# Receptance's shifted term on TensorE, bisection by levels, tanh gates, and ScalarE for x1's layer norm

**Trace summary.** The page is one execution under the profiler, slowest core; times in us unless marked ns, Lnnn a source line. Parts: engine busy times, 40 slices in busy tenths (PEclk is TensorE's granted clock), DMA queues, the critical chain, the costliest instruction groups (busy, mean ns, idle before and its releaser), DMA issues.

```text
span 276.6 us, 2953 instructions
## 1 busy us (share of the span) xinstructions
PE 189.2 (68%) x781; PEld 112.4 (41%) x781; DVE 212.8 (77%) x620; ACT 177.9 (64%) x284; POOL 149.2 (54%) x146
## 2 busy tenths in 40 slices
PE   2995867776700143654893859993799999999910
PEld 2872423323200042512671726653347475444410
DVE  3956899999999999699999953999379797757220
ACT  2362649686708900587798299985299899996210
POOL 8135996414130004778687878888865826300730
PEclk9997995997975555555899599998699999999985
DMA  6801469830000000111132324122323314430690
GB/s 177 233 0 56 115 152 238 261 153 0 0 0 0 2 0 11 40 30 40 40 31 40 39 50 41 41 22 38 39 30 28 28 9 39 40 38 0 76 142 9
DMA packets 28532, 16.12 MB, mean 58 GB/s; under 512 B 7446, under 2 KB 27718, under 8 KB 28486
## 3 DMA queue, kind: packets, MB, share of 16 engines
q0 software_dynamic: 9856, 6.43, 18.3%
q1 hardware_dynamic: 18230, 9.51, 12.3%
q10 hardware_dynamic: 432, 0.01, 0.1%
HBM read 9.52 MB, written 8.52 MB: 65 GB/s over the span
## 4 chain that ended last, share of the span: by engine, by line
PE 32%; DVE 23%; POOL 16%; issue 12%; ACT 9%; DMA 2%; DVEq 1%; ACTq 0%
POOL out L460 10%; PE mv_ps L1209 7%; POOL gath L452 5%; PE mm L1199 4%; PE mm L1038 3%; DVE cand L783 3%; PE mv_ps L1133 3%; PE moe L1177 2%; DVE st L851 2%; PE moe L1168 2%; DVE xtok L900 2%; PE small L1199 2%; DVE st L790 2%; DVE hit L766 2%; DMA brow<-in_br 2%
## 5 line engine op out<-in xcount | busy, mean ns | idle before, releaser
L460 POOL DMA_INDIRECT out<-xtok,idx x32 | 54.0, 1689 | 20.9 <-issue 8.5
L452 POOL DMA_INDIRECT gath<-xn_rows,idx x32 | 40.9, 1279 | 38.1 <-DVE idx L914 28.1
L1168 PE MATMUL moe<-xtok,wup 128*128 128x512 f32 (+1 forms) x48 | 27.8, 693 | 11.1 <-ACT htok L595 6.0
L1209 PE MATMUL mv_ps<-vb,wcp 128*128 128x512 f32 x64 | 28.8, 592 | 0.0
L993 DVE TENSOR_TENSOR vb<-mm,kd 128x512 f32<-128x512 f32 x22 | 15.1, 689 | 15.5 <-PE mm L1199 15.2
L1177 PE MATMUL moe<-wdn,htok 128*128 128x128 f32 (+1 forms) x192 | 26.2, 299 | 0.0
L1177 PEld LDWEIGHTS moe<-wdn,htok 128*128 128x128 f32 (+1 forms) x192 | 25.4, 214 | 1.7 <-issue 1.0
L428 POOL TENSOR_TENSOR rb<-rb,gath 128x512 f32<-128x512 f32 x8 | 11.6, 1454 | 22.0 <-ACT rb L527 21.7
L486 POOL DMA_DIRECT2D out<-ca x8 | 10.3, 1488 | 23.1 <-ACT ca L647 20.9
L420 POOL TENSOR_SCALAR htok<-xtok,negm,rs 128x128 f32<-128x128 f32 x32 | 14.8, 485 | 12.9 <-DVE nb L730 8.3
L1199 PE MATMUL mm<-rb,wcm 128*128 128x512 f32 x44 | 21.2, 592 | 0.0
(11 more groups left out here) (192 smaller groups left out, 495.1 us busy)
## 6 DMA issues: line engine op xcount, KB each, us to landing
xtok<-in_x SPq DMA_DIRECT2D x8, 256.0 KB, 5.3
xn_rows<-htok SPq DMA_DIRECT2D x4, 512.0 KB, 3.4
out<-ca POOLq DMA_DIRECT2D x8, 256.0 KB, 4.8
wdn<-in_W_down SPq DMA_DIRECT2D x2, 512.0 KB
wup<-in_W_up SPq DMA_DIRECT2D x1, 682.0 KB
gath<-xn_rows,idx POOLq DMA_INDIRECT x32, 2.5
out<-xtok,idx POOLq DMA_INDIRECT x32, 3.3
wdn<-in_W_down SPq DMA_DIRECT2D x1, 340.0 KB
```

The lines of the kernel that those rows point to most:

```text
L452: g.indirect_dma_start(out=gath[:, e, k, :], out_offset=None, in_=xn_rows[:, :], in_offset=bass.IndirectOffsetOnAxis(ap=idx[:, e * NG + k: ...
L460: g.indirect_dma_start(out=out_rows, out_offset=bass.IndirectOffsetOnAxis(ap=idx[:, e * NG + k:e * NG + k + 1], axis=0), in_=yo[:, s, k, : ...
L1168: t.matmul(moe[j % 2][0:fj, :], wup[:, e // EG, P * j:P * j + fj], xg[:, e % 2, :], start=True, stop=True).then_inc(up_psum, 1)
L1209: last = t.matmul(mv_ps[:, :], wcp[:, j, :], rel[:, b % 2, j, :], start=(j == 0), stop=(j == NJ - 1))
```

**Starting point.**

| | us |
|---|---|
| median of three runs | 279.01 (276.77 to 279.16) |
| the profiled execution | 278.5 |
| its span in the trace | 276.6 |
| VectorE busy | 212.8 (77%) |
| TensorE busy | 189.2 (68%) |
| ScalarE busy | 177.9 (64%) |
| GpSimd busy | 149.2 (54%) |

**Computes.**

```python
xn = layernorm(x)                                  # x: (8, 512, 128)
# RWKV block on xn
kvr = layernorm(xn, g1, b1) @ W_tm                 # k, v, r
k, v, r = mixed with the row before by tmk, tmv, tmr
r = sigmoid(r * tmr + xn_prev * (1 - tmr))
y = wkv(time_decay, time_first, k, v)              # recurrence over 512 rows, log-sum-exp state
x1 = xn + r * y
xp = x1 shifted by one row (the last row comes first)
n2 = layernorm(x1, g2, b2)
kk = (n2 @ W_cm) * cmk + xp * (1 - cmk)
rr = sigmoid(n2 * cmr + xp * (1 - cmr))
a = x1 + rr * (square(relu(kk)) @ W_cp)
# expert choice on xn: 8 experts take their 512 best of 4096 tokens
S = softmax(xn @ Wr + br)
G, idx = top_k(S.T, 512)
out_e = silu(xn[idx] @ W_up[e // 2] + b_up) @ W_down[e] + b_down[e]
f = zeros.at[idx].add(G * out_e)
return x + a + f
```

**Modification.**

- Receptance: TensorE adds the shifted term with a second matmul into the same PSUM tile (a diagonal weight prev_r times xT); GpSimd's receptance_term goes. ScalarE applies tanh(r / 2) as it evicts, and the users of the gate take 0.5 * (tanh + 1) in VectorE's scalar_tensor_tensor. The two other sigmoids become tanh in the same way, and the list of table loads is fixed by hand.
- Bisection: a step takes the next level from the count in one instruction; exponents are counted on the shifted bits, mantissas on scaled values.
- h token-major: batches 2 to 7 move from ScalarE to GpSimd.
- The two relus ahead of the decay's exponentials move from VectorE to ScalarE, and so does the last instruction of x1's layer norm. The channel mix's shifted term is multiplied in VectorE's eviction instead of on ScalarE.

```diff
+        ACT_ROWS = 2
...
-        ORDER = [("ln", 0), ("ln", 1), ("gates", 0), ("ln", 2), ("fetch", 0), ("eexp", 0), ("eexp", 1),
-                 ("ln", 3), ("widen", 0), ("gates", 1), ("fetch", 1), ("narrow", 0), ("widen", 1), ("fetch", 2),
+        ORDER = [("logs_and_exps", 0), ("ln", 0), ("ln", 1), ("ln", 2), ("fetch", 0), ("eexp", 0), ("eexp", 1),
+                 ("ln", 3), ("silu_and_tanh", 0), ("gates", 0), ("widen", 0), ("gates", 1), ("fetch", 1), ("narrow", 0), ("widen", 1), ("fetch", 2),
...
-                 ("gates", 2), ("fetch", 4), ("gates", 3), ("narrow", 2), ("widen", 3), ("xn2T", 0), ("eexp", 2),
-                 ("fetch", 5), ("narrow", 3), ("eexp", 3), ("up", 0), ("widen", 4), ("squares", 0), ("xn2T", 1),
+                 ("fetch", 4), ("narrow", 2), ("widen", 3), ("normalised", 0), ("xn2T", 0), ("logs_and_exps", 1),
+                 ("eexp", 2), ("fetch", 5), ("narrow", 3), ("eexp", 3), ("silu_and_tanh", 1), ("gates", 2), ("gates", 3), ("up", 0), ("widen", 4), ("squares", 0), ("normalised", 1), ("xn2T", 1),
...
-                 ("up", 3), ("squares", 2), ("rr", 1), ("narrow", 7), ("xn2T", 2), ("down", 2), ("squares", 3),
-                 ("x2tok", 0), ("up", 4), ("xn2T", 3), ("rr", 2), ("squares", 4), ("down", 3), ("x2tok", 1),
+                 ("up", 3), ("squares", 2), ("rr", 1), ("narrow", 7), ("normalised", 2), ("xn2T", 2), ("down", 2), ("squares", 3),
+                 ("x2tok", 0), ("up", 4), ("normalised", 3), ("xn2T", 3), ("rr", 2), ("squares", 4), ("down", 3), ("x2tok", 1),
...
-            def receptance_term(b):
-                pool.wait_ge(xT_ready, b + 1)
-                link(g.tensor_scalar(rterm[:, b % 2, :], xT[:, b, 0:T], omc["tmr"], 0.0, ALU.mult, ALU.add))
-                pool.wait_ge(r_copied, b + 1)
-                g.tensor_tensor(rb[:, b, :], rb[:, b, :], rterm[:, b % 2, :], ALU.add).then_inc(r_ready, 1)
+            def h_rows(b):
+                for q in range(Q):
+                    f = b * Q + q
+                    last = g.tensor_scalar(vb[:, b, P * q:P * q + P], xtok[:, b, P * q:P * q + P], negm[:, f:f + 1],
+                                           rs[:, 1, f:f + 1], ALU.add, ALU.mult)
+                last.then_inc(h_pool_ready, 1)
...
+            g.tensor_scalar(prev_r[:, :], ident[:, :], omc["tmr"], 0.0, ALU.mult, ALU.add).then_inc(prev_ready, 1)
...
+                if b >= ACT_ROWS:
+                    h_rows(b)
...
-            for b in range(B):
-                receptance_term(b)
...
-            h_token_major(0)
-            h_token_major(1)
+            for b in range(ACT_ROWS):
+                h_token_major(b)
...
-            def copy_r(b):
+            def receptance_gate(b):
...
-                a.copy(rb[:, b, :], kvr_ps[b % 2][2][:, :]).then_inc(r_copied, 1)
+                a.activation(rb[:, b, :], kvr_ps[b % 2][2][:, :], ACT.Tanh, scale=0.5).then_inc(r_ready, 1)
...
-                    copy_r(b)
+                    receptance_gate(b)
...
-                        h_token_major(b + 2)
...
-            act.wait_ge(r_ready, B)
-            for i in range(PAIRS):
-                a.activation(rb[:, 2 * i:2 * i + 2, :], rb[:, 2 * i:2 * i + 2, :], ACT.Sigmoid)
...
             def eexp(i):
...
+                a.activation(ca[:, 2 * i:2 * i + 2, :], kd[:, 2 * i:2 * i + 2, :], ACT.Relu, bias=negw[:, 0:1])
+                a.activation(cb[:, 2 * i:2 * i + 2, :], kd[:, 2 * i:2 * i + 2, :], ACT.Relu, bias=col["time_decay"],
+                             scale=-1.0).then_inc(relu_ready, 1)
+                act.wait_ge(relu_ready, PAIRS + i + 1)
...
-                a.activation(cb[:, 2 * i:2 * i + 2, :], cb[:, 2 * i:2 * i + 2, :], ACT.Exp).then_inc(eexp_ready, 1)
+                a.activation(cb[:, 2 * i:2 * i + 2, :], cb[:, 2 * i:2 * i + 2, :], ACT.Exp, scale=-1.0).then_inc(eexp_ready, 1)
             def gates(i):
...
-                a.activation(kd[:, 2 * i:2 * i + 2, :], kd[:, 2 * i:2 * i + 2, :], ACT.Sigmoid, bias=col["time_first"])\
+                a.activation(kd[:, 2 * i:2 * i + 2, :], kd[:, 2 * i:2 * i + 2, :], ACT.Tanh, bias=half_u[:, 0:1], scale=0.5)\
...
+            def normalised(i):
+                act.wait_ge(rs2_ready, i + 1)
+                for b in (2 * i, 2 * i + 1):
+                    act.wait_ge(tp_copied, tp_turn["x1tok", b] + 1)
+                    for q in range(Q):
+                        f = b * Q + q
+                        last = a.activation(ca[:, b, P * q:P * q + P], ca[:, b, P * q:P * q + P], ACT.Identity,
+                                            bias=nb[:, f:f + 1], scale=rs[:, 0, f:f + 1])
+                    last.then_inc(xn2_ready, 1)
...
-                a.activation(kd[:, pr, :], xT[:, pr, 0:T], ACT.Copy, scale=omc["cmk"])
...
             def rr(i):
...
-                a.activation(cb[:, 2 * i:2 * i + 2, :], cb[:, 2 * i:2 * i + 2, :], ACT.Sigmoid).then_inc(rr_ready, 1)
+                a.activation(cb[:, 2 * i:2 * i + 2, :], cb[:, 2 * i:2 * i + 2, :], ACT.Tanh, scale=0.5).then_inc(rr_ready, 1)
...
-            table = "sigmoid"
+            def logs_and_exps(n):
+                a.preload_act_table_set("natural_log_exp_and_others")
...
+            def silu_and_tanh(n):
+                a.preload_act_table_set("silu_and_others")
...
             for kind, n in ORDER:
...
-                if kind in ("ln", "eexp") and table != "ln and exp":
-                    a.preload_act_table_set("natural_log_exp_and_others")
-                table = {"ln": "ln and exp", "eexp": "ln and exp", "widen": "silu", "gates": "sigmoid",
-                         "rr": "sigmoid"}.get(kind, table)
-                {"ln": ln, "eexp": eexp, "gates": gates, "fetch": fetch, "widen": widen, "narrow": narrow,
-                 "x1tok": x1tok, "xn2T": xn2T, "mix_terms": mix_terms, "rr": rr, "squares": squares, "x2tok": x2tok}.get(kind, lambda n: None)(n)
+                {"logs_and_exps": logs_and_exps, "silu_and_tanh": silu_and_tanh, "ln": ln, "eexp": eexp, "gates": gates, "fetch": fetch, "widen": widen, "narrow": narrow,
+                 "x1tok": x1tok, "normalised": normalised, "xn2T": xn2T, "mix_terms": mix_terms, "rr": rr, "squares": squares, "x2tok": x2tok}.get(kind, lambda n: None)(n)
...
-            def reach():
+            MIN_EXP = 101
+            ENOUGH = KTOP - 0.5
...
+            def count_reaching(value, scale):
...
-                    v.tensor_scalar(hit[:, :], pE[:, :], cand[:, 0:1], 0.0, ALU.is_ge, ALU.add, accum_out=cnt[:, 0:1])\
-                        .then_inc(cnt_ready, 1)
+                    v.scalar_tensor_tensor(hit[:, :], value[:, :], scale, level[:, 0:1].broadcast_to([P, W]),
+                                           ALU.mult, ALU.is_ge, accum_out=cnt[:, 0:1]).then_inc(cnt_ready, 1)
...
+            def lower_half():
+                v.tensor_scalar(lower[:, :], level[:, :], 2.0, -0.5, ALU.mult, ALU.add).then_inc(lower_ready, 1)
...
+            def next_level():
+                link(v.scalar_tensor_tensor(level[:, :], cps, ENOUGH, lower[:, :], ALU.is_ge, ALU.add))
             def exponent_step(n):
...
-                h = EXP_STEPS[n] / 2
-                if h >= 1:
-                    link(v.tensor_scalar(ok[:, :], cps, KTOP - 0.5, 2.0 ** h - 2.0 ** -h, ALU.is_ge, ALU.mult))
-                    link(v.scalar_tensor_tensor(cand[:, :], ok[:, :], 2.0 ** -h, cand[:, :], ALU.add, ALU.mult))
-                    reach()
+                dve.wait_ge(lower_ready, n + 1)
+                next_level()
+                count_reaching(expo, 1.0 / EXP_STEPS[n])
+                if n < len(EXP_STEPS) - 2:
+                    lower_half()
+                else:
+                    v.tensor_scalar(lower[:, :], level[:, :], -2.0, 254.0, ALU.mult, ALU.add).then_inc(lower_ready, 1)
             def mantissa_step(n):
...
-                link(v.tensor_scalar(ok[:, :], cps, KTOP - 0.5, 0.5, ALU.is_ge, ALU.subtract))
-                link(v.scalar_tensor_tensor(cand[:, :], ok[:, :], delta[:, 0:1], cand[:, :], ALU.mult, ALU.add))
-                reach()
-                v.tensor_scalar(delta[:, :], delta[:, :], 0.5, None, ALU.mult)
+                dve.wait_ge(lower_ready, n + len(EXP_STEPS) + 1)
+                next_level()
+                count_reaching(pE, scl[:, 0:1])
+                v.tensor_scalar(scl[:, :], scl[:, :], 2.0, None, ALU.mult)
+                lower_half()
...
             def mix_v(b, s):
...
-            v.memset(cand[:, :], TINY * SCALE * 2.0 ** EXP_STEPS[0])
+            v.memset(level[:, :], 1.0)
...
-            reach()
+            count_reaching(pE, 2.0 ** (127 - MIN_EXP - EXP_STEPS[0]))
+            v.tensor_scalar(expo[:, :], pE[:, :].bitcast(I32), MAN_BITS, None, ALU.logical_shift_right)
+            v.memset(lower[:, :], (MIN_EXP + EXP_STEPS[0]) / EXP_STEPS[0] - 0.5).then_inc(lower_ready, 1)
...
-            link(v.tensor_scalar(ok[:, :], cps, KTOP - 0.5, 0.5, ALU.is_ge, ALU.mult))
```

(97 more changed lines are left out.)

**Forecast.** Three stages set the end in turn: VectorE's bisection, GpSimd's gathers and scatters, then TensorE from 218 us on. Sum: 279 - 3.5 (bisection) + 4.5 (relus) - 1 (scatters) + 2 (tail) = 281 us, range 273 to 287.

**Effect.** Slower: a run takes 4.1% more time than it did.

| | median us (range, runs) | kernel before, same chip | ratio (95% interval) |
|---|---|---|---|
| changed kernel | 288.60 (288.26 to 291.13, 4) | 277.89 | 1.0409 (1.0317 to 1.0502) |

The changed kernel is 4.1% slower. Its profiled execution took 288.27 us, with a span of 286.5 us (276.6 before). VectorE is busy 192.6 us (212.8 before), ScalarE 169.2 (177.9), TensorE 195.9 (189.2), GpSimd 151.0 (149.2). VectorE and ScalarE do less, and the kernel takes longer.

The account below looks back on a forecast made before the run.

Parts of the forecast that it names:

- the likeliest of three outcomes: Whole kernel: slower by over 1%, chance 0.41; against it faster by over 1%, 0.32, and within 1%, 0.27.
- the bisection's gain: Bisection: 3.5 us net, from about 3.5 for the shorter step and 4 for ended hold-ups, less 4 charged.
- 2 us for pair 2: Tail: ScalarE normalises pair 2 only after expert 7's scaling while TensorE waits to transpose; 2 us more.
- delay GpSimd's first scatter by 4.5 us: Before the scatters: two relus of 1.15 us per pair, two pairs before expert 0's Silu; every scatter 4.5 us later.
- The 1 us that the forecast gave back: Scatters: fewer VectorE instructions beside them may return 1 us.
- GpSimd's gathers: Middle stage: GpSimd's gathers and scatters, almost without a break from 136.8 us, set the end until the last gather.
- the shorter step: Bisection: one linked instruction (ok, 146 ns) fewer and an unlinked one more per step; about 3.5 us over 30 steps.
- the end of the hold-ups by GpSimd's additions: Bisection: threshold updates average 404 ns, undisturbed 220; without receptance's additions on GpSimd, 22 long ones return about 4 us.
- The 4 us charged against them: Bisection: Receptance's second matmul, eight times in TensorE's queue, and 24 more GpSimd instructions beside VectorE cost an estimated 4 us.
- The strongest case for the other side: Extra matmuls fit under VectorE's work, dropped table loads and additions count fully; bisection gives 8 us, relus cost 2: 273 us.

**Why the prediction was wrong.**

The forecast was 281 us, slower, with 273 to 287 us as the range; 288.6 us were measured (the kernel before took 277.9 on the same chip). The direction was right, as the likeliest of three outcomes at a chance of 0.41. The forecast named both causes of loss, x1's norm and the relus on ScalarE, but priced them at 2 and 4.5 us, where putting them back showed 17.0 and 7.5. It also priced the bisection's gain at 3.5 us, where 10.8 were measured; that the errors partly cancel, and the miss is no larger than 7.6 us, is luck.

**The main cause.** The change made the kernel slower because it put the last instruction of x1's layer norm into ScalarE's fixed list, behind expert, exponential and squaring work, while TensorE, which also goes through its list in order, stood waiting to transpose the result. With that instruction alone put back on VectorE the kernel took 272.5 us, 6.3 us less than before the change; so this part costs 17.0 us. The trace has TensorE waiting 14.6 us for it: 2.9 us for pair 0 of the batches, 7.5 for pair 1, 3.8 for pair 2 and 0.5 for pair 3. Two things come on top of these waits: with the norm back on VectorE, TensorE also waits 2.8 us less for expert 4's Silu, and it is not at half its clock for so long (the granted clock from 160 to 192 us is 0.68 in the changed kernel, 0.89 with the norm back). In the changed kernel TensorE stood from 168.3 us on, its granted clock was 0.50 from 172 to 190 us, and the matmuls of expert 4's down projection took 4.8 us there, 2.9 before. On VectorE the same instruction took 340 ns against 482 at the median, and no engine is recorded as waiting for it.

**The step that failed most: the norm was charged only in the tail.** The forecast had 2 us for pair 2, whose norm runs behind expert 7's scaling, where 3.8 us were waited; pairs 0 and 1, over 10 us of waits, were left out. ScalarE was busy only 45.3 of the 60 us from 136 to 196 before, which looks like room; but the room is not where the list has the instruction: pair 1's norm had its factors at 147.7 us and ran at 182.7 us, behind the relus and exponentials of pairs 2 and 3, two table loads, two gates, a Silu and a batch of squarings. With only the list changed, so that pairs 0 and 1 are normalised in two idle stretches of ScalarE (6.9 and 3.6 us long), the kernel took 278.1 us: 11.4 of the 17.0 us came back with no instruction taken away. The price per instruction was off as well: the forecast took 1.15 us for four, which is what an expert's scaling by one column takes (368 ns each at the median), while eight of the norm, with a column for scale and one for bias, took 3.2 us. The Trainium skill, "ScalarE: Activation LUTs", § What ACT_TABLE_LOAD costs, gives 186 ns plus 0.833 ns an element and about 93 ns for each column operand; for 128 elements and two columns that is an estimate of 479 ns. The trace agrees, with a median of 482 ns.

**The relus: the first half was priced well, the second left out.** The forecast had the two relus ahead of each pair's exponentials delay GpSimd's first scatter by 4.5 us. From the count of the ties, when the threshold is known, to the scatter the changed kernel took 3.4 us longer than the kernel before, and 3.1 us longer than with the relus alone back on VectorE. But pairs 2 and 3 have relus too, ahead of expert 4's Silu, for which TensorE stood 7.1 us, and 2.0 with the relus back. With the relus alone back on VectorE the whole kernel took 282.1 us, so they cost 7.5 us. The 1 us that the forecast gave back because fewer VectorE instructions run beside the scatters did not show: a scatter took 1744 ns on GpSimd in the mean, 1689 before.

**What sets the middle of the kernel.** The forecast let GpSimd's gathers set the time until the last one. In the changed kernel they no longer did: the last gather was issued at 186.2 us, and TensorE came to expert 7's rows only at 201.8. Before, TensorE waited 6.2 us for these rows. With that wait gone, the loss shrank from 10.6 us at expert 4's down projection to 6.1 at expert 7's rows.

**The bisection: a gain of 3.5 us forecast, 10.8 measured.** The forecast gave 3.5 us for the shorter step and 4 for the end of the hold-ups by GpSimd's additions; VectorE was busy 46.5 us from the first count to the ties instead of 56.0, so as amounts of its time they were somewhat low (the update went from 550 to 145 ns). The 4 us charged against them for the second matmul and for GpSimd's new work did not come in the changed kernel: VectorE waits 2.3 us there for counts, 2.6 before. And the move of h, the layer norm of xn, from ScalarE to GpSimd was counted as a cost only. Put back on ScalarE alone, it lengthens the stretch from 50.3 to 55.3 us. So three limits lay on top of each other: VectorE's step, GpSimd's hold on VectorE, and ScalarE's loop feeding TensorE. The kernel before with only the bisection by levels gained 1.8 us in this stretch, with only receptance's second matmul 2.2 us, though VectorE then waited 4.5 us for counts; both together, with h still on ScalarE, gave 5.8, and all three 10.8. Part of this may be the clock: TensorE's granted clock in the stretch was 0.84 before, 0.85 and 0.88 with one part alone, and 0.94 with both and with all three. No run separates that.

**GpSimd's hold.** In the kernel before, it was the update of the threshold that lasted as long as GpSimd's addition for receptance; with only the bisection by levels, the update ran at 146 ns and the count, undisturbed before, took up to 1.5 us and ended 0.28 us after the addition. The eight counts held in this way made the counts 6.8 us longer together (23 of them at a mean of 782 ns, where the median is 485), which took back most of what the shorter step saves. The Trainium skill, "SBUF — State Buffer", § Who interferes with whom, has it that a VectorE instruction with two SBUF inputs contends with a GpSimd instruction that reads SBUF. The runs agree: the update before and the count by levels read two or more SBUF operands, and these two were held; the count before (one tile and a column of threshold) stayed at 479 ns. With receptance off GpSimd the update fell from 404 to 220 ns.

**Sum.** With norm and relus both on VectorE again the kernel took 267.6 us, 11.2 us less than before: the rest of the change is worth its bisection and little else, although ScalarE loads 5 tables instead of 15, at 1.28 us each. What the gates by tanh and the multiplied evictions are worth by themselves was not tested. The strongest case for the other side, in which the bisection gives 8 us and the relus cost 2, came to 273 us; the 272.5 us of the kernel without the norm's move agree with it in the number alone, since that case kept the norm on ScalarE.

**What to carry to other kernels.**

An engine that goes through a fixed list, as ScalarE does here, has no free time as such, only idle stretches at given places. When an instruction is moved to it, find the place in the list, ask when the input is ready and who waits for the output, and price the wait, not the busy time; here the input was ready at 147.7 us and the instruction ran at 182.7, while another engine stood for it.

Where three engines feed each other in a tight loop, one part's change alone can show almost nothing: here the shorter bisection step gave 1.8 us and the second matmul 2.2, both 5.8, and with h moved as well 10.8.

**What the runs showed that was not expected.**

GpSimd's additions of two tiles stretched the VectorE instruction with two SBUF inputs that met them: in the kernel before an update of 0.22 us to 0.99 (beside an addition of 1.66 us), and in the kernel before with only the bisection by levels a count of 0.48 us to 1.52 (beside one of 1.26 us). The hold did not vanish when the update was rewritten; it went to the count, which now had two such inputs. GpSimd's shorter instructions with one input tile held the count far less: in the changed kernel, with 52 of them in and around the bisection's first half, the longest count on mantissas took 565 ns and the mean was 502. Of these GpSimd instructions, the 128x128 ones that were there before had a mean of 580 ns instead of 490, but a median of 452 instead of 454: a few long ones make the difference. What made those long was not tested.
